# A fill on GpSimd between every two gathers of a pairwise-interaction kernel

**Profile.** One profiled execution on the slowest core, in us unless ns is written; L12 is line 12 of the kernel. 1 busy time (PEld: TensorE's weight loads), 2 busy tenths in 40 slices (PEclk: granted clock), 3 DMA queues, 4 the chain that ended last, 5 costly groups with the idle time before them and its releaser, 6 DMA issues.

```text
span 1235.6 us, 30329 instructions
## 1 busy us (share of the span) xinstructions
PE 1075.4 (87%) x13964; PEld 460.8 (37%) x13964; DVE 628.0 (51%) x658; ACT 142.6 (12%) x219; POOL 485.1 (39%) x518
## 2 busy tenths in 40 slices
PE   1675738899989888999998999999999999999998
PEld 0453514343334233334343443334343343333333
DVE  0331412264546343656665654556664655589880
ACT  0100110101001101201010021210010020210101
POOL 7444373325543343454445433354445423400000
PEclk9877858898999799999999999999999999999999
DMA  9100010001110000010011000000011000000000
GB/s 334 38 17 18 16 26 15 14 12 21 19 20 14 15 17 13 15 22 18 18 20 19 18 14 13 15 19 19 19 19 20 19 10 15 16 3 2 3 3 0
DMA packets 24375, 29.24 MB, mean 24 GB/s; under 512 B 13365, under 2 KB 13623, under 8 KB 24122
## 3 DMA queue, kind: packets, MB, share of 16 engines
q0 software_dynamic: 16384, 16.81, 7.0%
q1 hardware_dynamic: 7856, 10.49, 2.5%
q10 hardware_dynamic: 10, 0.01, 0.0%
HBM read 27.27 MB, written 0.01 MB: 22 GB/s over the span
## 4 chain that ended last, share of the span: by engine, by line
PE 83%; issue 11%; another core or an unknown queue 3%; DVE 2%; POOL 1%; DMA 1%; ACT 0%; DVEq 0%; ACTq 0%; POOLq 0%
PE y L631 46%; PE accs L649 25%; PE y L611 3%; PE y L693 3%; PE y L710 2%; DVE prod L576 2%; PE y L681 2%; PE y L686 1%; PE y L723 1%; POOL rows L384 1%; DMA rows<-tbl,ids_sb 0%; ACT xt L430 0%; PE y L662 0%; DMA ids_sb<-ids 0%
## 5 line engine op out<-in xcount | busy, mean ns | idle before, releaser
L576 DVE TENSOR_TENSOR prod<-y,xt 128x1024 f32<-128x1024 f32 (+3 forms) x570 | 587.4, 1080 | 561.4 <-PE y L631 376.7
L384 POOL DMA_INDIRECT rows<-tbl,ids_sb x512 | 484.4, 946 | 595.2 <-DVE prod L576 306.5
L631 PE MATMUL y<-xt,kw 64*32 64x512 f32 (+2 forms) x8432 | 646.5, 560 | 66.7 <-issue 52.4
L649 PE MATMUL accs<-prod,ones_strip 64*32 64x512 f32 (+2 forms) x4960 | 356.2, 526 | 66.8 <-issue 65.4
L631 PEld LDWEIGHTS y<-xt,kw 64*32 64x32 f32 (+1 forms) x8432 | 236.1, 114 | 419.6 <-issue 378.6
L649 PEld LDWEIGHTS accs<-prod,ones_strip 64*32 64x32 f32 x4960 | 150.5, 112 | 233.6 <-issue 208.6
L430 ACT COPY xt<-y 128x1024 f32<-128x1024 f32 (+2 forms) x48 | 34.9, 728 | 606.2 <-PE y L611 510.2
L611 PE MATMUL y<-ident,rows 128*128 128x128 f32 x256 | 42.4, 289 | 20.6 <-DMA rows<-tbl,ids_sb 13.4
L548 DVE TENSOR_REDUCE z_rows<-rows 128x8 f32<-128x512 f32 (+2 forms) x80 | 42.9, 570 | 14.9 <-DMA rows<-tbl,ids_sb 12.1
L611 PEld LDWEIGHTS y<-ident,rows 128*128 128x128 f32 x256 | 28.7, 142 | 48.8 <-issue 45.0
L693 PE MATMUL y<-h_in,w_sb 128*128 128x512 f32 (+2 forms) x80 | 31.9, 544 | 3.1 <-ACT h_in L461 3.1
(11 more groups left out here) (22 smaller groups left out, 67.3 us busy)
## 6 DMA issues: line engine op xcount, KB each, us to landing
rows<-tbl,ids_sb POOLq DMA_INDIRECT x512
kw<-pair_k SPq DMA_DIRECT2D x14, 512.0 KB
w_sb<-w SPq DMA_DIRECT2D x1, 1024.0 KB
w_sb<-w SPq DMA_DIRECT2D x1, 512.0 KB
kw<-pair_k SPq DMA_DIRECT2D x1, 384.0 KB
kw<-pair_k SPq DMA_DIRECT2D x1, 256.0 KB, 3.7
w1z_sb<-w1z SPq DMA_DIRECT2D x1, 256.0 KB
ids_sb<-ids SPq DMA_DIRECT2D x1, 240.0 KB, 2.7
```

The costliest lines, as they stand in the source:

```text
L384: pool.indirect_dma_start(out=rows[:, s, c, h, :], out_offset=None, in_=tables[f], in_offset=bass.IndirectOffsetOnAxis(ap=ids_sb[:, b, f:f ...
L576: nc.vector.tensor_tensor(prod_part(t, d, n), y_part(t, d, n), x, ALU.mult).then_inc(y_read, n)
L631: last = nc.tensor.matmul(y[columns, h, :], kw[part, d, columns], xt[part, slot_of(t, units[h][0] // 2), 0:w], start=True, stop=True)
L649: last = nc.tensor.matmul(accs[32 * q:32 * q + 32, n, 0:w], ones_strip[part, STRIPS - 1 - s:2 * STRIPS - 1 - s], prod_part(t, u // 2)[part ...
```

**Starting point.**

| what | value |
|---|---|
| median time | 1234.74 us |
| profiled execution: its time, its span | 1237.37 us, 1235.6 us |
| PE (TensorE matmul) busy | 1075.4 us, 87%, 13964 matmuls |
| DVE (VectorE) busy | 628.0 us, 51% |
| POOL (GpSimd) busy | 485.1 us, 39% |
| 512 gathers, line 384 | 484.4 us busy, 946 ns each, first at 2.7 us, last at 1080.2 us |
| longest idle of POOL before a gather, by what ended it | VectorE's multiply 306.5 us, issue 131.3 us |
| chain that ended last | PE 83%, issue 11%, unknown queue 3% |
| last MLP starts | 1207.40 us |
| queue of instruction loads (q8) | 111 packets, 1.82 MB |

**Computes.**

```python
e = jnp.stack([tbl_0[ids[:, 0]], ..., tbl_31[ids[:, 31]]], axis=1)   # (2048, 32, 64)
II, JJ = np.triu_indices(32, k=1)
z = jnp.sum(e, axis=-1)
outer = jnp.einsum('bpd,pde,bpe->bp', e[:, II, :], kernels, e[:, JJ, :])
h = jnp.concatenate([z, outer, dense_ctx], axis=1)
h = jnp.maximum(h @ W_top1 + b_top1, 0.0)
h = jnp.maximum(h @ W_top2 + b_top2, 0.0)
y = h @ W_top3
```

**Modification.** A scratch tile of 128 x 640 f32 is added. Before every gather but the first, GpSimd writes zeros to it. The fill stands ahead of the gather's wait for a number of steps, and behind the wait for its slot. From the second fill on, GpSimd first waits for the fill before it. Nothing reads the scratch tile.

```diff
+PAUSE_COLUMNS = 640
...
+        spare = sb("spare", [P, PAUSE_COLUMNS])
...
+        paused = sem("paused")
...
             pool.wait_ge(first_ids_loaded, 16)
+            made = 0
             for t in range(TILES):
...
                             steps = steps_before_gather(t, k, rowsets(t) * h + c) if t > 0 else 0
+                            if made > 1:
+
+                                pool.wait_ge(paused, made - 1)
+                            if made > 0:
+                                pool.memset(spare[:], 0.0).then_inc(paused, 1)
+                            made += 1
                             if steps > 0:
 
                                 pool.wait_ge(y_read, steps)
```

**After the run.** The edit saved 18.2% of the run time.

The kernel with the fills takes 1011.24 us, the median of 8 runs (1010.29 to 1013.87); the kernel before took 1235.97 us in the runs beside them. The ratio is 0.8182, with a 95% interval of 0.8169 to 0.8195: 18% faster.

The account below looks back on a forecast made before the run. The prediction took TensorE, starved beside gathers, as the bound before and GpSimd after: 2.7 us, 512 x 1.95 = 998, 52 steps (67) and the MLP (35) make about 1103, with remaining waits 1115 us; range 1055 to 1205.

Parts of the forecast that it names:

- starved, not busy: TensorE where gathers run: bound the kernel but lacked work, starting only 3 matmuls in 5 us with no tile wait shown.
- 0.65 us of TensorE per gather: Middle tile with 128 gathers: TensorE time lost, from 273.5 us taken against near 190 us needed.
- the limit moves to GpSimd: With fills, 128 gathers at 1.95 us take 250 us a tile, over the 190 us that TensorE needs.
- the period: GpSimd's time from one gather to the next with the fill: about 1.95 us, against 1.25 us before.
- a fill of about 0.6 us: GpSimd's added zero write of 640 columns: about 0.6 us, at most 1.0, from 0.10 for 1 column and 0.20 for 128.
- remaining waits: Allowance added at the end of the sum, raising about 1103 us to 1115 us.
- that the instructions are late by DMA: A guess: back-to-back gathers delay TensorE's instructions, which also come by DMA; gathers farther apart cost much less.

**Why the direction was right and the time too high.**

**The main cause.** Gathers that GpSimd issues back to back, one every 1.25 us, starve TensorE. Well into such a train TensorE started 2.7 matmuls per us (19 in 7 us in the tile of 384 samples; 17 in 6 us, or 2.8, in one of 512); its full rate is 18.6 (four steps and their sums, 96 matmuls, in 5.15 us). The fill puts gathers 1.77 us apart, TensorE runs at 17.7 matmuls per us beside them, and the limit passes to GpSimd: 2.8 us, 511 periods of 1.766 us and 103.5 us from the last gather to the end are the span of 1008.6 us. The kernel took 1011.24 us in place of 1235.97. With the fill cut to 1 column it took 1248.32 us and the gain was gone; with 1280 columns it took 1280.87 us, which GpSimd's longer period of 2.29 us explains. With no fill, but each gather held until the one before had landed, TensorE ran four steps in 5.15 us again, though that kernel took 1593.85 us because its gathers were about 3 us apart (1592.1 / 512 = 3.1).

**Right: the profile said starved, not busy.** The prediction read 3 matmuls in 5 us, with no wait shown, as a loss that came with the gathers, and put it at 0.65 us of TensorE per gather. With plain copies from SyncE in place of the gathers, and the lookup left out, the kernel took 838.23 us beside 1237.80 for the kernel before, which is 0.78 us per gather. The busy share of 87% hid the loss. The lower clock was not what held TensorE back: right after a train of gathers, at 185 to 190 us of the kernel before, 86 matmuls started while the clock still stood at 0.50, the lower of its two levels (PE, PEld, DVE, ACT and POOL busy with their counts, then the granted clock):

```profile
185.00:190.00 5.00, 3.63 (x86) 2.64 (x93) 0.00 (x0) 0.00 (x0) 0.00 (x0) 0.50 0.00 0
```

**Right: the limit moves to GpSimd, and the time is a sum of periods.** The sum of the prediction was 2.7 us + 512 periods + 102 us for the end of the last tile; the first gather started at 2.79 us, no later one waited longer than 0.2 us, and the end took 103.5 us.

**Wrong: the period.** This is the step that put the time too high. The prediction took 1.95 us from one gather to the next; it was 1.766. The prediction's own terms, a fill of about 0.6 us on top of the whole of today's 1.25, give only 1.85; the remaining 0.10 us has no source. Against 1.85 two terms were off, one each way: the idle time before a gather was 0.17 us with the fill and no longer 0.30, and the fill took 0.65 us. So a gather, a fill and the idle time make 0.95 + 0.65 + 0.17 = 1.77 us, and the prediction was 0.10 + 0.13 - 0.05 = 0.18 us too high on each. 512 x (1.95 - 1.766) are 94 us. The 12 us allowed for "remaining waits" did not occur at all, for GpSimd never waited longer than 0.2 us. Together these 106 us lead from 1115 us to the profiled span of 1008.6 us; the median time lies 2.6 us above that. An idle time of 0.30 us with no releaser was taken as a fixed part of the gather, when 0.13 of it was gone with a fill in between; why, the profile does not show. The range began at 1055 us, and with a term multiplied by 512 a tenth of a microsecond is 51 us: it should have been wider at the low end.

**Not foreseen: how sharply spacing acts.** With a fill of 320 columns in place of 640, gathers 1.50 us apart, TensorE started 7.8 matmuls per us in a train, and the kernel took 1182.69 us. Half the fill brought 51 us (1233.63 - 1182.69) of the 222 that the whole one brings. From 1.25 to 1.50 us between gathers TensorE gained 5 matmuls per us, from 1.50 to 1.77 another 10. At 320 columns GpSimd was not the limit: it still waited 199.2 us for VectorE's multiply, so its gathers went on coming in trains between waits. The prediction assumed that a period of 1.95 us would be far enough and had no row at any spacing between back to back and no gathers at all; that 640 columns were enough, and half of them not, was luck.

**Not borne out: that the instructions are late by DMA.** The prediction guessed that gathers delay TensorE's instructions, which also come by DMA. The trace of the kernel before speaks against this. The queue of instruction loads brought 111 packets for TensorE's 27928 matmuls and weight loads, one for 252 of them. From 170.5 to 193 us, the last 13 us of a train of gathers and 10 us beyond it, no packet of that queue started; the only queue with packets there is that of the gathers (packets, MB, share of 16 engines):

```profile
q0 software_dynamic: 360, 0.36, 8.0%
```

Yet in the same window, with the train over, TensorE started 69 matmuls in 2.19 us:

```profile
187.56 2.19 PE L649 MATMUL accs<-prod,ones_strip 64*32 64x128 f32 x69 [0.28 <-issue]
```

These instructions, and those before them that started one by one in the train, had been loaded before 170.5 us or by a packet already on its way then. So the loads were not what TensorE lacked in this stretch. The Trainium skill (page Runtime: NRT & Kernel Launch, section Instruction fetch mechanics) says that an engine's instructions are streamed over a DMA queue of its own in blocks of 16 KiB, and holds this to be mostly hidden. This case agrees on the block (1.82 MB in 111 packets, 16.4 KB each), and this stretch shows nothing against the hiding.

**What stays open.** By what path gathers starve TensorE is not shown. The gaps lie between matmuls of one sum, where the program has no wait; weight loads are late in the same way; ScalarE's copies of 512 columns took 0.62 us in a train of gathers as they did away from it. With plain copies of 128 rows from SyncE in place of the gathers, 0.86 us apart in the densest stretch read, TensorE was not starved and the kernel took 838.23 us, so it is not the amount of row traffic. The Trainium skill (page DMA: Bandwidth & Descriptors, section SWDGE vs HWDGE vs iDMA) says that GpSimd writes its descriptors by software into rings and that an engine drains a ring packet by packet. The packets do differ here: the rows of a gather came in 16 packets of 2048 bytes, those of a plain copy in 128 of 256 bytes. Whether packets, descriptor making or scattered addresses are the reason no run here tells.

**What to carry to other kernels.**

Where TensorE idles on "issue", or starts far fewer matmuls per microsecond than elsewhere in the same trace, look at what GpSimd does at that moment: in this kernel a train of gathers held it back, and spacing them out was worth more than GpSimd's time cost. Count matmuls per stretch rather than busy time (the kernel with 320 columns had PE at 95% and was 171 us slower than the one at 88%). Once the spaced engine is the limit, the time is its period times its count, so add the period up from rows, check that its terms give it, and ask which idle time among them will stay. Expect a best spacing, and try several: here fills of 1, 320, 640 and 1280 columns gave 1248, 1183, 1011 and 1281 us, too short a fill starving TensorE and too long a one making it wait for GpSimd.

**What the runs showed of the hardware.**

- GpSimd's idle time before a gather was 0.17 us behind a fill of 640 columns, against 0.30 us between two gathers with nothing between; the gather took 0.95 us and the fill 0.65. Fills of 1, 320, 640 and 1280 columns took 0.12, 0.38, 0.65 and 1.18 us.
- With a fill of 1 column the period stayed at 1.25 us: 0.12 us of fill and 0.19 us of idle time stand where 0.30 us of idle time stood.
- TensorE in the stretches read beside gathers: 2.7 matmuls per us at 1.25 us from one to the next, 7.8 at 1.50, 17.7 at 1.77; 18.6 away from them.
- In a starved stretch of 22.5 us no packet of the instruction queue started, and TensorE started 69 matmuls in 2.19 us at its end: its instructions were not late by DMA there.
- SyncE issued plain DMAs of 128 rows of 256 bytes every 0.86 us in one stretch, with TensorE starting 26.8 matmuls of 128 samples per us beside them; in another, at 1.25 us on average, four steps of 512 samples kept 5.15 us.
